# A decoder layer with a gated delta rule: the order of work where the block solve ends and the value heads begin

**Profiler page.** The page is one execution under the profiler, slowest core; times in us unless marked ns, Lnnn a source line. Parts: engine busy times, 40 slices in busy tenths (PEclk is TensorE's granted clock), DMA queues, the critical chain, the costliest instruction groups (busy, mean ns, idle before and its releaser), DMA issues.

```text
span 2422.6 us, 52808 instructions
## 1 busy us (share of the span) xinstructions
PE 2188.9 (90%) x15709; PEld 1577.9 (65%) x15709; DVE 1936.6 (80%) x2871; ACT 1425.3 (59%) x3032; POOL 1084.3 (45%) x1200
## 2 busy tenths in 40 slices
PE   6989999979988999989899999899889999578886
PEld 3654777765746777756547777656467777377674
DVE  4998788857997888758987888579978887689996
ACT  3867555546865555548675555468655555136665
POOL 0540555531612555515405555416125555466661
PEclk9999999979999999979999999799999999689997
DMA  1115111111142121211151111111431111301000
GB/s 36 47 48 189 45 59 59 61 53 45 41 142 96 61 61 61 69 34 45 43 193 46 61 61 61 53 44 41 139 98 61 61 59 56 111 22 32 24 14 16
DMA packets 170295, 154.14 MB, mean 64 GB/s; under 512 B 13648, under 2 KB 145296, under 8 KB 170192
## 3 DMA queue, kind: packets, MB, share of 16 engines
q1 hardware_dynamic: 167888, 150.78, 19.8%
q10 hardware_dynamic: 2304, 2.10, 0.2%
HBM read 115.08 MB, written 37.75 MB: 63 GB/s over the span
## 4 chain that ended last, share of the span: by engine, by line
PE 70%; DVE 14%; issue 8%; ACT 5%; POOL 1%; DMA 1%; DVEq 1%; SPq 0%; ACTq 0%; POOLq 0%
PE ps L1173 12%; PE ps L1248 9%; PE ps L1357 8%; PE ps L1300 8%; PE ps L1344 6%; PE ps L1336 5%; PE ps L1314 5%; PE ps L1161 5%; PE ps L1350 3%; DVE ps L1941 2%; PE ps L1309 2%; DVE arena L856 2%; ACT arena L613 1%; PE ps L2058 1%; PE ps L1189 1%
## 5 line engine op out<-in xcount | busy, mean ns | idle before, releaser
L984 DVE SCALAR_TENSOR_TENSOR arena<-ps,convwb,arena 128x508 f32<-128x508 f32 (+2 forms) x384 | 283.9, 739 | 21.0 <-DVE arena L984 1.2
L469 POOL TENSOR_TENSOR diag<-gam,kkm x208 | 159.9, 769 | 289.4 <-ACT arena L630 151.8
L519 POOL TENSOR_TENSOR gl<-arena,gh 128x512 fp32r<-128x512 f32 x128 | 163.8, 1280 | 278.0 <-ACT gh L713 278.0
L713 ACT CAST gh<-arena 128x512 fp32r<-128x512 f32 x128 | 79.3, 619 | 338.0 <-DVE arena L1020 338.0
L856 DVE SCALAR_TENSOR_TENSOR arena<-ps,convwb,arena 128x508 f32<-128x508 f32 (+2 forms) x384 | 255.2, 733 | 8.3 <-ACT arena L613 8.3
L1173 PE MATMUL ps<-xh,wh 128*128 128x512 f32 x512 | 227.0, 443 | 21.6 <-DVE wl L878 14.0
L456 POOL TENSOR_TENSOR wl<-w_raw,wh 128x256 fp32r<-128x256 f32 x128 | 95.1, 743 | 319.8 <-ACT wh L592 319.8
L1300 PE MATMUL ps<-arena 32*32 32x224 f32 (+3 forms) x4096 | 217.0, 311 | 8.7 <-DVE arena L975 8.7
L1008 DVE TENSOR_TENSOR arena<-arena,ps 32x512 f32<-32x512 f32 x128 | 88.9, 694 | 157.1 <-PE ps L1314 157.1
L1173 PE MATMUL ps<-xl,wh 128*128 128x512 f32 x512 | 206.6, 404 | 0.0
L1173 PE MATMUL ps<-xh,wl 128*128 128x512 f32 x512 | 204.6, 400 | 0.0
(11 more groups left out here) (241 smaller groups left out, 5558.0 us busy)
## 6 DMA issues: line engine op xcount, KB each, us to landing
w_raw<-in_L_attn_W_qkv SPq DMA_DIRECT2D x256, 128.0 KB, 2.4
zs_scratch<-diag SPq DMA_DIRECT2D x64, 512.0 KB, 2.7
arena<-zs_scratch SPq DMA_DIRECT2D x128, 256.0 KB, 2.9
wo<-in_L_attn_W_out SPq DMA_DIRECT2D x128, 128.0 KB, 2.0
diag<-in_L_attn_W_z SPq DMA_DIRECT2D x64, 128.0 KB, 2.3
w_raw<-in_L_attn_W_z SPq DMA_DIRECT2D x32, 128.0 KB, 2.4
zw<-in_L_attn_W_z SPq DMA_DIRECT2D x32, 128.0 KB, 2.3
gam<-in_x SPq DMA_DIRECT2D x4, 512.0 KB, 4.4
```

Of the source, the lines that this page charges most:

```text
L469: pool.tensor_tensor(diag[q, bass.ds(kh * 2 * GB, 2 * GB), :].rearrange("p (h b) t -> p h b t", h=2), gam[q, bass.ds(2 * kh, 2), :, q], kk ...
L519: pool.tensor_tensor(gl, g32, gh.bitcast(F32), ALU.subtract).then_inc(c_low, 1)
L984: nc.vector.scalar_tensor_tensor(acc, bank(2, GB, P)[:, :, 0:P - tap], convwb[:, tap, bass.ds(2 * kh + h + 2 * KH, 1)], acc, ALU.mult, ALU ...
```

**Old kernel.**

| | before |
|---|---|
| median of 3 runs | 2425.03 us (2424.85 to 2428.54) |
| profiled execution's own time | 2424.33 us |
| its span | 2422.6 us |
| TensorE matmul busy | 2188.9 us, 90% |
| VectorE busy | 1936.6 us, 80% |
| ScalarE busy | 1425.3 us, 59% |
| GpSimd busy | 1084.3 us, 45% |
| share of TensorE in the chain that ended last | 70% |
| share of VectorE in that chain | 14% |
| mean granted TensorE clock | 0.951 |

**Reference program.**

```python
mixed_qkv = hidden_states @ W_qkv
mixed_qkv = _causal_conv1d(mixed_qkv, conv_w, conv_b)     # 4 taps over time
mixed_qkv = mixed_qkv * jax.nn.sigmoid(mixed_qkv)         # silu
query, key, value = ...                                   # 16 key heads, 32 value heads of 128
def step(state, inp):
    q_t, k_t, v_t, g_t, b_t = inp
    state = state * jnp.exp(g_t)[..., None, None]
    kv_pred = jnp.einsum('bhk,bhkv->bhv', k_t, state)
    delta = b_t[..., None] * (v_t - kv_pred)
    state = state + jnp.einsum('bhk,bhv->bhkv', k_t, delta)
    return (state, jnp.einsum('bhk,bhkv->bhv', q_t, state))
rms = core * jax.lax.rsqrt(jnp.mean(core * core, axis=-1, keepdims=True) + EPS)
out = (rms * norm_gamma * jax.nn.sigmoid(z)).reshape(B, S, value_dim) @ W_out
```

**Patch.** Four edits, all between the solve and the loop of units. ScalarE runs the first tap of unit 0 ahead of its first inverse copies rather than after three of them, and copies six of the eight parts rather than seven; VectorE copies two rather than one (`BY_ACT` is 6). VectorE runs the other three taps of unit 0 ahead of its inverse copies rather than after `inverse_part`. TensorE runs the projection of unit 1 and the transpose of unit 0 ahead of the systems of unit 0 rather than after them. ScalarE copies the systems of unit 0 out (`pqe`) after the silu of unit 0 and the first tap of unit 1 rather than before both.

```diff
--- before.py
+++ after.py
@@ -282,7 +282,7 @@
         INV_BANKS = (4, 5, 6, 7, 3)
         ROW_BANKS = (2, 3)
         EVAC = SB // 4
-        BY_ACT = 7
+        BY_ACT = 6
         MIDDLE = SB // 2
         LATE = 3
         PER_LATE = NSB * LATE + EVAC - BY_ACT
@@ -717,12 +717,11 @@
                     act.wait_ge(b_itr, g * EVAC + m + 1)
                     nc.scalar.copy(diagI[:, 4 * r:4 * r + 4, :], bank(INV_BANKS[m % 5], 4, P)).then_inc(b_inv, 1)
 
-                for m in range(3):
-                    inverse_out(m)
                 act.wait_ge(b_v, solved(g, 9))
                 apart(act)
                 vtap0(0, n0)
-                inverse_out(3)
+                for m in range(4):
+                    inverse_out(m)
                 round_vz(ld_wv, v_proj, v_hi, g * NU + 1, 1, 0, 0)
                 for i in range(2):
                     act.wait_ge(st_zs[i], 16 * (NU // 4) * (g + 1) + 16)
@@ -731,9 +730,9 @@
                     inverse_out(m)
                 act.wait_ge(b_v, solved(g, 1))
                 apart(act)
-                pqe(n0, 0)
                 vsilu(n0)
                 vtap0(1, n0 + 1)
+                pqe(n0, 0)
 
                 def unit(u, n, i, j2, prev=True, prev2=True, later=True, later2=True):
                     if later2:
@@ -1022,6 +1021,8 @@
                 dve.wait_ge(b_v, 2 * (SB - 1) * (g + 1))
                 apart(dve)
                 n_part(0, 0)
+                for tap in range(1, TAPS):
+                    vtap(0, 0, n0, tap)
                 for i in range(2):
                     dve.wait_ge(st_zs[i], 16 * (NU // 4) * (g + 1) + 16)
                 apart(dve)
@@ -1033,8 +1034,6 @@
                 dve.wait_ge(b_late, PER_LATE * (g + 1))
                 apart(dve)
                 inverse_part(0, 0)
-                for tap in range(1, TAPS):
-                    vtap(0, 0, n0, tap)
 
                 def unit(n, kh, h, kh1, h1, j=0, prev=True, prev2=True, later=True, later2=True):
                     w_open(kh, n, h)
@@ -1360,8 +1359,8 @@
 
                 def unit(n, i, prev=True, prev2=True, prev3=True, later2=True):
 
-                    vtrans(n)
                     if prev:
+                        vtrans(n)
                         systems(n)
                     if prev3:
                         wout(n - 3)
@@ -1407,9 +1406,10 @@
                 pe.wait_ge(b_inv, BY_ACT * (g + 1))
                 pe.wait_ge(b_late, PER_LATE * (g + 1))
                 apart(pe)
-                systems(n0)
                 for k in range(DK):
                     vproj(n0 + 1, k)
+                vtrans(n0)
+                systems(n0)
                 unit(n0, 0, prev=False, prev2=False, prev3=False)
                 unit(n0 + 1, 1, prev2=False, prev3=False)
                 unit(n0 + 2, 0, prev3=False)
```

**After the run.** The kernel now needs 0.7% less time.

| | before | after |
|---|---|---|
| median | 2425.22 us (2424.85 to 2428.54, 4 runs) | 2407.84 us (2406.23 to 2410.62, 4 runs) |
| ratio, 95% interval | | 0.993 (0.9914 to 0.9946) |
| span of the profiled execution | 2422.6 us | 2404.5 us |
| TensorE matmul busy | 2188.9 us | 2182.9 us |
| VectorE busy | 1936.6 us | 1940.9 us |

The kernel is 17.4 us faster, 4.35 us for each of the four groups. The timeline of the kernel after, first group, shows the same stretch as the earlier trace rows.

The account below looks back on a forecast made before the run. Between solve and loop no engine is full and a chain sets the pace. Gains of 8 us (half clock) or 13.6 us (full clock) over four groups led to a value between, nearer the upper: 2414 us, range 2406 to 2420.

Parts of the forecast that it names:

- VectorE's three taps of unit 0 fit into its wait and the inverses are ready as before: Between solve and loop: 2.29 us of taps go into 2.22 us of VectorE idle time; both copies end near 231.9.
- The second projection no longer stands behind the systems; the third one follows from there: On TensorE, unit 1's projection avoids 1.67 us of systems and 0.49 us of waiting; unit 2's starts about 239.2, not 241.17.
- What the clock gives back: If unit 1's moved projection runs at full clock, it is over 1.5 us earlier; unit 2 is projected near 237.8.
- its two cases: Unit 1's moved projection at half clock: 2.0 us a group, 8 us in all; at full clock: 3.4 us, 13.6 us.
- The upper case: Unit 1's moved projection runs at full clock, unit 2 is projected near 237.8: 3.4 us a group, 13.6 us.
- The shift lasts to the end of the group: In the loop behind, TensorE is the full engine, so the earlier start should last to the group's end, four times.
- The way to the slower side: projection and transpose ahead of the systems, all at half clock: Ahead of the systems, 3.6 us at half clock; systems slowed by 1.5 us too put `step_a` at 239.6, about 2427 us.

**Why the prediction was right, and which step of it was mis-sized.**

The forecast was 2414 us (2406 to 2420); 2407.84 us were measured.

The main cause: the change cuts TensorE's waits in the stretch between the block solve and the loop of units (in the first group from 4.6 to 2.1 us), and this pays twice, about half by a shorter chain and half by TensorE's clock. From the first inverse transpose to the first output product (the head of a group) the four groups took 105.3 us before and 87.3 us after. With TensorE's waits in the old kernel mostly filled by matmuls whose result nothing reads, and nothing else changed, the four took 93.7 us and the kernel 2410.7 us, so half clock cost 11.6 us there. With the waits filled in the changed kernel too, they took 84.2 us. The new order is therefore worth 9.5 us at full clock (93.7 less 84.2), and the changed kernel gets back 8.5 us of the clock's 11.6 (3.1 are still lost: 87.3 less 84.2). These sums come from one profiled execution of each kernel; by the medians of the two filled kernels (2410.7 and 2404.6 us) the order is worth 6.1 us. Of the 2.4 us a group that the order is worth by the heads, the early taps alone give 1.0 us: in the one group in which they ran without the new TensorE order at full clock, the stretch took 22.4 us, against 23.4 us in the old kernel with its waits filled.

Point by point, where the second projection is that of unit 1, which the change moved, and the third that of unit 2:

- *VectorE's three taps of unit 0 fit into its wait and the inverses are ready as before.* Right. The taps took 2.30 us where VectorE had idled 2.22 us. The VectorE copy that the systems need started 4.8 us after the first inverse transpose, against 5.4 us before, even a little sooner.
- *The second projection no longer stands behind the systems; the third one follows from there.* Right. In the first group the third projection started 14.6 us after the first inverse transpose before and 10.7 us after. Over the four groups it came 3.4 to 4.1 us sooner, 15.1 us in sum, where the forecast had 2.0 us a group with the second projection at half clock and 3.4 us with it at full clock. In all four groups it ran at full clock. As forecast, `step_a` and no longer VectorE's taps is what the third projection follows.
- *What the clock gives back.* This is the term that was mis-sized. The forecast gave it at most 1.4 us a group, as the difference of its two cases (8 and 13.6 us), and settled on 11 us, the middle of them. That size was right for the second projection alone: in the old kernel with its waits filled the third projection started 1.3 us sooner. The order itself gave 2.4 us a group up to that start (by the two kernels with filled waits), against 2.0 us. But the forecast stopped at the start of the third projection and left that one at half clock without saying so. In two of the four groups of the profiled execution it ran at full clock too, which gave 2.9 us more behind its start (18.0 less 15.1), and the filled old kernel shows that half clock cost 2.9 us a group in all. So the measured 17.4 us lies beyond both cases, and only the width of the range covers it. The upper case with the third projection counted would have come to 19 us (13.6 and 4 times 1.4).
- *The shift lasts to the end of the group.* Borne out in sum: 18.0 us in the heads, 18.1 us in the spans. But not group by group: behind the first two heads 1.4 and 1.0 us were lost again, and behind the last two 2.5 and 1.8 us gained.
- *The way to the slower side: projection and transpose ahead of the systems, all at half clock.* It did not happen in the changed kernel, yet it is real. With TensorE's new order and ScalarE's later copy of the systems, but without the early taps, the second projection waited 4.32 us, the systems took 2.84 us rather than 1.67 us, and the kernel took 2430.4 us, against 2426.6 us for the old kernel. The early taps, with VectorE's second copy, but without the new order, gave 2415.3 us. The order pays only behind the early taps.

The Trainium skill, "TensorE: Matmul & The Clock Gate", section "A second HAM failure mode: psum-queue depth-cycling", says that a TensorE which idles briefly and often between groups of matmuls can have its clock go down and up again. A trace of this case agrees: in the old kernel with only the first wait filled, with waits of 0.83 and 1.13 us left in place behind it, the clock went to 0.50 (measured from 241 to 245 us).

What stays open: the granted clock of the loops changed between executions (0.96 to 0.98) with no edit there, and with the early taps alone some 3 us of 9.1 us came from outside the heads (2.3 us of 13.9 us in the old kernel with its waits filled, by the spans). No run isolated this. Nor is it shown why, with nearly the same waits, the clock fell in some groups and not in others. That ScalarE copies six parts and VectorE two was not run by itself.

**What to carry to other kernels.**

A short wait of TensorE in a stretch that is otherwise busy can cost more than its length, as here: read the granted clock and the distance from matmul to matmul of what comes right behind it, and carry the clock through every later stretch of the chain, not only the first. Filling the waits with matmuls whose result nothing reads, in the unchanged kernel, prices the clock alone and does it before any reordering. Here that gave 16.0 us by the medians, nearly as much as the change, and 11.6 us of it can be placed in the four heads. An order that profits from a filled wait has to go in together with the work that fills it: the new order without the early taps gave +3.8 us, the early taps without the order -11.4 us, and both together -17.4 us, each against the old kernel of its own series.

**What the runs showed of the hardware.**

- TensorE's granted clock was at its lower level of two (0.50, that is 1.2 of 2.4 GHz) after waits of only 2.17 and 0.49 us with 1.67 us of work between them. The 1.67 us of work right behind the longer wait still ran at full clock (1.00 from 232 to 234 us). With that wait filled down to 0.58 us, the clock went down behind a pair of 0.83 and 1.13 us, some 1 us after the second of them, in the middle of a projection.
- The same instructions with the same or nearly the same waits got either clock. With the early taps alone, a wait of 1.74 us in the first group was followed by 0.23 us from matmul to matmul, one of 1.74 us in the fourth group and one of 1.91 us in the second by 0.43 us. The Trainium skill, "TensorE: Matmul & The Clock Gate", section "What's actually happening", says that the number of slow matmuls of one kernel varies from run to run; here it varies between the groups of one execution.
- Matmuls whose result nothing reads cost no time where they stood in waits: with 13 of them in each group the old kernel was 16.0 us faster (2410.7 against 2426.6 us).
